# Moving the statistics of a first layer norm and a clamp into the first chunks' main stage

## The chip, the cores and the metric

The kernel runs on one core of a Trainium2 chip, as one program with five engines that take their instructions in order: TensorE (PE in the profile; its weight loads are PEld), VectorE (DVE), ScalarE (ACT), GpSimd (POOL) and SyncE (SP, which only issues transfers). Engines wait for one another by semaphores. The metric is the device time of one execution in microseconds (us), less is better.

## The reference

The input x has 8 batches of 1024 tokens with 128 features. Six modulation vectors per batch (shift, scale and gate for two blocks) come from `silu(c) @ wmod`; each gate is clamped away from zero: its sign times the larger of its absolute value and 0.25.

1. `h = layernorm(x) * (1 + ca) + sa`. This is the first norm: mean and variance over the 128 features of each token.
2. An attention-like block on h: two small dense layers with a tanh, two more with a relu give `x_trans`; softplus of a dense layer of it gives `delta`; then for 128 x 16 state entries `dA = exp(-celu(delta * A))`, weighed with C and summed, plus a second term from `delta * x_trans * B * C`. `x = x + ga * block(h)`.
3. A second norm, modulated by `cb` and `sb`, then a router over 8 experts (the largest logit wins, with its softmax probability as gate), the chosen expert's two-layer GELU network, and `x = x + gb * that`.

## The kernel before, in words

The 8192 tokens are 16 chunks of 512. The chunks pass through a software pipeline with 16 slots per chunk: every step of a chunk has a place in slots (negative ones lie under earlier chunks), given per engine by the tables `TENSOR_SLOTS`, `SCALAR_SLOTS`, `VECTOR_SLOTS` and `POOL_SLOTS`; `pipeline` sorts the steps of all chunks by these places and writes them out in that order. So the order on each engine is fixed, and a place says nothing of time: each instruction starts when the one before it on its engine lets it and its semaphores are there. After the chunks, the tokens stand grouped by expert in device memory and 72 tiles of 128 rows go through the experts; the change doesn't touch that part.

What a chunk does, with the names used below (line numbers are the profile's):

- **normed** (L925, VectorE): x minus mean, times reciprocal deviation, to `xn`; TensorE turns it (L659) into ps_2. Then h1 (ACT L514), z1 (PE L665), a1 (ACT L519), z2 (PE L669), th (DVE L937), three ScalarE steps for tanh, z3 (PE L679, L680), a3 (ACT L540), z4 (PE L684), **xt** (ACT L546), z5 (PE L688).
- **softplus in** (DVE L942), exp and log on ScalarE (L556, L560), **delta** (DVE L951), dx (DVE L957), zc (PE L692) for crep (ACT L552), zb (PE L698), **cb** (DVE L964), s (PE L703), y2 (DVE L973).
- the main stage: 16 blocks of 128 x 512. Six groups of two or three matmuls (PE L714) into three banks; on each an exp (ACT L568), then the **argument** (DVE L980), for each two blocks an exp of 1024 columns (ACT L575) and a product with crep on GpSimd (L1203, 8 per chunk), then sums on TensorE (L722). The matmuls of a group wait for the arguments of the blocks whose banks they take over.

Beside this, steps that run once are laid between the first chunks' steps. For the first norm, VectorE does per chunk four BN_STATS (L882, `ln1_stats`) and four BN_AGGR (L888, `ln1_moments`); the chunks are in four groups `LN1`, and per group there is one variance instruction (L894, `nve`), a log and an exp on ScalarE (L502, L507) and three small instructions of a Newton step (L901 to L903), after which `normed` of these chunks may run. The table `ln1_at` places the statistics. The clamp of the gate rows is five instructions (L838, L840 to L843) over 128 x 1024 numbers (`clamped(mod_r, ...)`), with `g_work` and `mod_r` in SBUF. Its result is first used at slot 43.82 of chunk 0 (`gate_rows`).

Of the kernel before, what the change touches and what calls it, by code (L numbers as in the profile page):

```python
# [34 lines left out]
NCH = T // CH  # L35
# [113 lines left out]
def build(nc, a, out):  # L149
    with ExitStack() as ctx:  # L150
        def sb(name, shape, dt=F32):
            return ctx.enter_context(nc.sbuf_tensor(name, shape, dt))
# [103 lines left out]
        step = sb("step", [P, 2, E - 1])  # L256
# [136 lines left out]

        POOL_W = tuple((k, q, q + 2) for k in range(NK) for q in (0, 2))
        SCORES, RANKS, COUNTS = 64, 128, 192
        LN1 = ((0, 1), (1, 2), (2, 6), (6, NCH))
        BATCHES = ((0, 1, 2), (3, 4, 5), (6, 7, 8), (9, 10, 11), (12, 13), (14, 15))
        BANK = (0, 1, 2) * 4 + (0, 1, 2, 0)
        CHUNKS = dict(total=NCH, slots=SLOTS, ring=2, loop_from=3, rounds=5, turns=(-3, NCH + 4))
# [10 lines left out]
        def load_ring(e, table, at, limit):  # L410

            _, values = nc.values_load_multi_w_load_instructions(
                table[0:1, bass.ds(at, RING)], engines=[e.engine], min_val=0, max_val=limit)
            return values
# [25 lines left out]
        def ln1_of(c):  # L440

            if not c.static():
                return len(LN1)
            return 1 + [lo <= c.n < hi for lo, hi in LN1].index(True)

# [45 lines left out]
        def _(e):  # L491
# [7 lines left out]
            def ln1_log(g):  # L499
                lo, hi = LN1[g]  # L500
                e.wait_ge(var_ready, g + 1)
                e.activation(lnv[:, lo * J:hi * J], nve[:, lo * J:hi * J], ACT.Ln, scale=-2.0).then_inc(var_log, 1)  # L502

            def ln1_exp(g):
                lo, hi = LN1[g]
                e.wait_ge(var_log, g + 1)
                e.activation(r0[:, lo * J:hi * J], lnv[:, lo * J:hi * J], ACT.Exp, scale=-0.5).then_inc(rstd_ready, 1)  # L507

            def chunk_steps(c):
# [91 lines left out]
                def probs():  # L601
# [7 lines left out]
                    h1=h1, a1=a1_, tanh_1=tanh_1, tanh_2=tanh_2, tanh_3=tanh_3, a3=a3_,  # L609
                    x_trans=x_trans, softplus_1=softplus_1, softplus_2=softplus_2, c_rep=c_rep,  # L610
                    x1=x1, ln_var2=ln_var2, rstd2=rstd2, h2=h2, probs=probs)
            ln1 = [(at + 0.5 * i, lambda g=g, step=step: step(g)) for g, at in enumerate((-36, -22, -15.5, -3.5))
                   for i, step in enumerate((ln1_log, ln1_exp))]
            pipeline(e, chunk_steps, once=[(-32.5, silu_exp)] + ln1, **CHUNKS)

# [200 lines left out]
        def _(e):  # L816
            steps = [0]

            def then(ins):

                steps[0] += 1
                ins.then_inc(setup_chain, 1)
                e.wait_ge(setup_chain, steps[0])
# [11 lines left out]
            def clamped(g, absolute, sign):  # L835

                return [
                    lambda: then(e.scalar_tensor_tensor(out=absolute, in0=g, scalar=-1.0, in1=g, op0=ALU.mult,  # L838
                                                        op1=ALU.max)),
                    lambda: then(e.tensor_scalar(absolute, absolute, 0.25, None, ALU.max)),  # L840
                    lambda: then(e.tensor_scalar(sign, g, 0.0, 2.0, ALU.is_ge, ALU.mult)),
                    lambda: then(e.tensor_scalar(sign, sign, -1.0, None, ALU.add)),
                    lambda: then(e.tensor_tensor(g, sign, absolute, ALU.mult))]  # L843
# [30 lines left out]
            def gate_copy(half):  # L874
                e.wait_ge(setup_p, half + 2)
                then(e.tensor_copy(mod_r[:, half * B // 2:(half + 1) * B // 2, :].rearrange("p b d -> p (b d)"),
                                   (ps_o, ps_x)[half][:, :]))
# [13 lines left out]
            def ln1_variance(g):  # L891
                lo, hi = LN1[g]
                e.wait_ge(norm_ready, hi)
                e.tensor_scalar(nve[:, lo * J:hi * J], moments[:, lo * J:hi * J, 1], EPS, -0.5, ALU.add, ALU.mult)\  # L894
                    .then_inc(var_ready, 1)

            def ln1_newton(g):
                lo, hi = LN1[g]
                at = slice(lo * J, hi * J)
                e.wait_ge(rstd_ready, g + 1)  # L900
                then(e.tensor_tensor(newton[:, at], r0[:, at], r0[:, at], ALU.mult))  # L901
                then(e.tensor_tensor(newton[:, at], newton[:, at], nve[:, at], ALU.mult))
                e.scalar_tensor_tensor(out=moments[:, at, 1], in0=newton[:, at], scalar=1.5, in1=r0[:, at],  # L903
                                       op0=ALU.add, op1=ALU.mult).then_inc(rstd_done, 1)

            setup = ([(-32.5, silu), (-31.5, columns), (-29, constants), (-28, padding)]
                     + [(-24 + 0.5 * h, lambda h=h: gate_copy(h)) for h in range(2)]
                     + [(-21 + 0.1 * i, step) for i, step in
                        enumerate(clamped(mod_t[:, 2, :], mod_g[:, 0, :], mod_g[:, 1, :]))]
                     + [(-7.5 + i, step) for i, step in  # L910
                        enumerate(clamped(mod_r[:, :, :], *(g_work[:, i, :].rearrange("p (b d) -> p b d", b=B)
                                                            for i in range(2))))])
            ln1_at = (-40, -27, -20, -19, -18, -17) + tuple(-15 + 1.2 * i for i in range(NCH - 6))
            setup += [(ln1_at[k] + 0.2 * i, lambda k=k, step=step: step(k)) for k in range(NCH)
                      for i, step in enumerate((ln1_stats, ln1_moments))]
            setup += [(ln1_at[hi - 1] + 0.5, lambda g=g: ln1_variance(g)) for g, (lo, hi) in enumerate(LN1)]
            setup += [(at, lambda g=g: ln1_newton(g)) for g, at in enumerate((-35, -21, -14.5, -2))]

            def chunk_steps(c):
                def normed():  # L920
# [371 lines left out]
```

## Time and profile before

| | |
|---|---|
| median of 3 runs | 751.85 us (750.49 to 752.8) |
| the profiled execution | 755.04 us, span 752.6 us |
| busy: PE, DVE, ACT, POOL | 621.4, 514.1, 505.1, 450.7 us |
| chain that ended last: PE, ACT, DVE, issue | 64%, 11%, 9%, 8% of the span |

The profile gives the busy time of each engine and, in the chain of waits, what each last instruction waited for, followed back in time. No engine is busy throughout, so a stage is read by its chain. The first 61 us are the setup and the front of chunk 0 and 1; from 60.79 us on (chunk 1's `delta`) the main stage of chunk 0 runs, until 89.73 us (chunk 2's `delta`), and from there one chunk takes about 31.1 us.

### The profile page before, as it was taken

How to read it: one execution, taken by the hardware profiler on the slowest of the kernel's cores; microseconds unless marked ns; L12 is line 12 of the kernel's file. 1: busy time of each engine (PE TensorE's matmuls, PEld its weight loads, DVE VectorE, ACT ScalarE, POOL GpSimd, SP SyncE). 2: the span in 40 equal slices, each digit the busy share in tenths (PEclk: the TensorE clock that was granted, in tenths of full speed). 3: DMA queues.
4: the chain of work that ended last, by engine and by line, in shares of the span. 5: the costliest groups of instructions: out<-in, count | busy, mean ns of one | idle time of the engine just before them, and what ended most of it. 6: DMA issues, size and time to landing. Idle time of an engine off the chain costs nothing.

```text
span 752.6 us, 12891 instructions
## 1 busy us (share of the span) xinstructions
PE 621.4 (83%) x3444; PEld 335.2 (45%) x3444; DVE 514.1 (68%) x1535; ACT 505.1 (67%) x995; POOL 450.7 (60%) x268
## 2 busy tenths in 40 slices
PE   2667789889898898998989988897675499999994
PEld 2321234233442334333333433332224498999993
DVE  3786776686867767577685776866645466876683
ACT  1327778787787878778787787876641366666662
POOL 0004565686776866768776686776873145755573
PEclk9969979898797988979888798896765699999997
DMA  8900000010010100101011010110101535444440
GB/s 271 351 23 1 0 1 0 1 42 30 15 42 0 42 18 24 42 0 42 1 41 42 0 42 0 43 42 1 43 21 64 140 110 144 135 122 125 121 122 6
DMA packets 25309, 43.48 MB, mean 58 GB/s; under 512 B 5676, under 2 KB 17711, under 8 KB 25152
## 3 DMA queue, kind: packets, MB, share of 16 engines
q1 hardware_dynamic: 18880, 26.32, 12.0%
q0 software_dynamic: 6400, 16.82, 6.2%
q8 instruction: 12, 0.20, 0.1%
q14 instruction: 17, 0.14, 0.1%
HBM read 24.74 MB, written 18.91 MB: 58 GB/s over the span
## 4 chain that ended last, share of the span: by engine, by line
PE 64%; ACT 11%; DVE 9%; issue 8%; POOL 3%; DMA 3%; SPq 1%; DVEq 0%; ACTq 0%; POOLq 0%
PE ps_d L714 14%; PE ps L798 8%; PE ps_o L722 5%; PE ps L679 4%; PE ps L703 4%; ACT u L568 3%; DVE u L980 3%; PE ps L680 3%; ACT u L575 3%; PE ps L669 2%; PE ps L665 2%; PE ps L688 2%; DMA rows<-row,slot 2%; PE ps_o L808 2%; PE ps L808 2%
## 5 line engine op out<-in xcount | busy, mean ns | idle before, releaser
L1203 POOL TENSOR_TENSOR u<-u,crep 128x1024 f32<-128x1024 f32 x128 | 302.1, 2365 | 192.8 <-ACT u L575 191.0
L980 DVE SCALAR_TENSOR_TENSOR u<-ps_d,a_pos,u 128x512 f32<-128x512 f32 x256 | 181.1, 746 | 102.4 <-ACT u L568 101.1
L568 ACT ACTIVATE u<-ps_d,a_neg 128x512 f32<-128x512 f32 x256 | 160.1, 686 | 61.5 <-PE ps_d L714 60.3
L714 PE MATMUL ps_d<-delta,consts 32*128 32x512 f32 x512 | 132.7, 751 | 38.7 <-DVE u L980 38.5
L575 ACT ACTIVATE u<-u 128x1024 f32<-128x1024 f32 x128 | 135.4, 1058 | 9.0 <-DVE u L980 8.2
L1223 POOL DMA_INDIRECT out_dram<-u x72 | 84.7, 1176 | 72.9 <-DVE u L1187 46.4
L627 ACT ACTIVATE u<-ps,x_in 128x128 f32<-128x128 f32 x288 | 82.4, 369 | 50.5 <-PE ps L798 48.0
L798 PE MATMUL ps<-u,x_in 128*128 128x128 f32 x576 | 78.2, 280 | 7.8 <-issue 6.5
L714 PEld LDWEIGHTS ps_d<-delta,consts 32*128 32x128 f32 x512 | 34.6, 211 | 107.6 <-DVE u L980 72.1
L1214 POOL DMA_INDIRECT rows<-row,slot x64 | 63.8, 997 | 28.0 <-issue 16.4
L798 PEld LDWEIGHTS ps<-u,x_in 128*128 128x128 f32 x576 | 71.7, 196 | 8.9 <-issue 7.3
L722 PE MATMUL ps_o<-u,hsel 128*32 128x512 f32 x512 | 71.2, 633 | 1.8 <-POOL u L1203 1.8
L1165 DVE COPY x_in<-ffn 128x644 f32 x72 | 35.8, 497 | 12.9 <-DVE u L1177 2.9
L1187 DVE TENSOR_TENSOR u<-u 128x128 f32<-128x128 f32 x72 | 21.1, 292 | 23.0 <-issue 20.7
L703 PE MATMUL ps<-cb,eighth 128*128 128x512 f32 x32 | 31.9, 1098 | 4.6 <-DVE cb L964 4.6
L679 PE MATMUL ps<-h1t,wf 128*128 128x512 f32 x32 | 31.1, 1072 | 0.3 <-issue 0.2
L620 ACT ACTIVATE u<-ps_d 128x128 f32<-128x128 f32 x72 | 21.1, 293 | 15.0 <-PE ps_d L790 15.0
L688 PE MATMUL ps<-xt,w 128*128 128x512 f32 x32 | 18.8, 670 | 14.9 <-ACT xt L546 14.9
L790 PE MATMUL ps_d<-consts,u 128*128 128x128 f32 x72 | 20.2, 280 | 12.8 <-DMA u<-rows 12.8
L1169 DVE COPY x_in<-ffn 128x512 f32 x72 | 30.4, 422 | 0.0
L722 PEld LDWEIGHTS ps_o<-u,hsel 128*32 128x32 f32 x512 | 10.4, 110 | 44.6 <-issue 36.0
L540 ACT ACTIVATE a<-ps,bf_all 128x512 f32<-128x512 f32 x16 | 11.0, 687 | 26.7 <-PE ps L680 20.9
(175 smaller groups left out, 1028.9 us busy)
## 6 DMA issues: line engine op xcount, KB each, us to landing
u<-rows SPq DMA_DIRECT2D x72, 192.5 KB, 2.5
ffn<-ffn_W_dram SPq DMA_DIRECT2D x2, 2048.0 KB, 19.6
x_in<-x_dram SPq DMA_DIRECT2D x1, 3584.0 KB, 13.6
rows<-pad SPq DMA_DIRECT2D x8, 192.5 KB, 5.4
out_dram<-u POOLq DMA_INDIRECT x72, 2.9
rows<-row,slot POOLq DMA_INDIRECT x64, 2.8
consts<-consts_dram SPq DMA_DIRECT2D x1, 760.0 KB, 4.9
x_in<-x_dram SPq DMA_DIRECT2D x2, 256.0 KB, 3.4
```

The costliest lines, as they stand in the source:

```text
L568: e.activation(u[:, k, qd, :], ps_d[BANK[i]][:, :], ACT.Exp, scale=a_neg[:, NK * qd + k:NK * qd + k + 1]).then_inc(e_ready, 1)
L575: e.activation(two, two, ACT.Exp, scale=-1.0, bias=1.0).then_inc(g_ready, 1)
L627: ins = e.activation(hid[:, t.q % 2, f, :], (ps_0, ps_1)[t.q % 2][:, f * P:(f + 1) * P], ACT.Gelu, bias=w1s[:, t.q % 4, F + f:F + f + 1])
L679: e.matmul(ps_1[:, :], wf1[:, 0, :], h1t[:, :], start=True, stop=False)
L703: e.matmul(ps_2[:, :], eighth[:, :], cb[:, :], start=True, stop=True).then_inc(s_ready, 1)
L714: e.matmul(ps_d[BANK[i]][:, :], sel[rows_of, i // NQ, :], delta[rows_of, c.q, :], start=True, stop=True).then_inc(rep_ready, 1)
L722: ins = e.matmul(ps_o[32 * qd:32 * qd + 32, :], hsel[:, NK * qd + k, :], u[:, k, qd, :], start=(k == 0), stop=(k == NK - 1))
L798: ins = e.matmul((ps_0, ps_1)[t.q % 2][:, f * P:(f + 1) * P], w1s[:, t.q % 4, f * P:(f + 1) * P], xst[:, t.q % 2, :], start=True, stop=True)
L980: e.scalar_tensor_tensor(out=u[:, k, qd, :], in0=ps_d[BANK[i]][:, :], scalar=a_pos[:, g:g + 1], in1=u[:, k, qd, :], op0=ALU.mult, op1=ALU. ...
L1203: e.tensor_tensor(u[:, k, q0:q1, :], u[:, k, q0:q1, :], crep[:, c.q, :].unsqueeze(1).broadcast_to([P, q1 - q0, CH]), ALU.mult)\
L1214: e.indirect_dma_start(rows, bass.IndirectOffsetOnAxis(ap=slot[:, c.q, j:j + 1], axis=0), row[:, c.q, j, :], None, bounds_check=last_row, ...
L1223: e.indirect_dma_start(out, bass.IndirectOffsetOnAxis(ap=xs[:, t.q, ROW - 1:ROW].bitcast(U32), axis=0), ys[:, t.q, :], None, bounds_check= ...
```

## The change

Two tables of places on VectorE and one on ScalarE move. The groups of the first norm become chunk 0, chunk 1, chunk 2 alone, and chunks 3 to 15 together (before: chunks 2 to 5, and 6 to 15). The statistics of chunks 3 to 15 are spread from slot -12.7 to 7.7 (before they were done by slot -4), the clamp of the gate rows goes from slots -7.5 to -3.5 to slots 5 to 16.2, and the last group's log, exp and Newton step from slots -3.5 to -2 to slots 10 to 11.5. No instruction is added or removed on any engine; TensorE, GpSimd and SyncE keep their order, and only the sizes of the variance, log, exp and Newton instructions change with the groups.

```
-        LN1 = ((0, 1), (1, 2), (2, 6), (6, NCH))
+        LN1 = ((0, 1), (1, 2), (2, 3), (3, NCH))
...
-            ln1 = [(at + 0.5 * i, lambda g=g, step=step: step(g)) for g, at in enumerate((-36, -22, -15.5, -3.5))
+            ln1 = [(at + 0.5 * i, lambda g=g, step=step: step(g)) for g, at in enumerate((-36, -22, -16.5, 10))
...
-                     + [(-7.5 + i, step) for i, step in
+                     + [(5 + 2.8 * i, step) for i, step in
...
-            ln1_at = (-40, -27, -20, -19, -18, -17) + tuple(-15 + 1.2 * i for i in range(NCH - 6))
+            ln1_at = (-40, -27, -19) + tuple(-12.7 + 1.7 * i for i in range(NCH - 3))
...
-            setup += [(at, lambda g=g: ln1_newton(g)) for g, at in enumerate((-35, -21, -14.5, -2))]
+            setup += [(at, lambda g=g: ln1_newton(g)) for g, at in enumerate((-35, -21, -15.5, 11.5))]
```

VectorE between the th of chunk 1 and the cb of chunk 0, before (`stats` and `moments` are the first norm's, `row` is the clamp's work space):

```order
L937 TENSOR_SCALAR th<-ps,smalls 128x512
L882 BN_STATS stats<-x_in 128x6 x4
L888 BN_AGGR moments<-stats 128x2 x4
L882 BN_STATS stats<-x_in 128x6 x4
L888 BN_AGGR moments<-stats 128x2 x4
L882 BN_STATS stats<-x_in 128x6 x4
L888 BN_AGGR moments<-stats 128x2 x4
L838 SCALAR_TENSOR_TENSOR row<-mod_r 128x1024
L964 SCALAR_TENSOR_TENSOR cb<-ps,smalls,crep 128x512
```

and now:

```order
L937 TENSOR_SCALAR th<-ps,smalls 128x512
L882 BN_STATS stats<-x_in 128x6 x4
L888 BN_AGGR moments<-stats 128x2 x4
L882 BN_STATS stats<-x_in 128x6 x4
L888 BN_AGGR moments<-stats 128x2 x4
L964 SCALAR_TENSOR_TENSOR cb<-ps,smalls,crep 128x512
```

One chunk's statistics and the first clamp instruction have left this place.

VectorE in chunk 0's main stage, from chunk 1's cb to chunk 2's delta, before:

```order
L964 SCALAR_TENSOR_TENSOR cb<-ps,smalls,crep 128x512
L980 SCALAR_TENSOR_TENSOR u<-ps_d,a_pos,u 128x512 x4
L925 TENSOR_SCALAR xn<-x_in,moments 128x128 x4
L980 SCALAR_TENSOR_TENSOR u<-ps_d,a_pos,u 128x512 x3
L942 TENSOR_SCALAR sp<-ps,smalls 128x512
L973 SCALAR_TENSOR_TENSOR y<-ps,mod_t,dx 128x512
L951 SCALAR_TENSOR_TENSOR delta<-ps,smalls,sp 128x512
```

and now, from the same cb on (the statistics of four chunks, L838, L840 and the variance stand ahead of it in this stage, between the arguments of the first three groups):

```order
L964 SCALAR_TENSOR_TENSOR cb<-ps,smalls,crep 128x512
L980 SCALAR_TENSOR_TENSOR u<-ps_d,a_pos,u 128x512 x2
L841 TENSOR_SCALAR row<-mod_r 128x1024
L901 TENSOR_TENSOR newton<-r 128x52
L902 TENSOR_TENSOR newton<-newton,nve 128x52
L903 SCALAR_TENSOR_TENSOR moments<-newton,r 128x52
L980 SCALAR_TENSOR_TENSOR u<-ps_d,a_pos,u 128x512 x2
L925 TENSOR_SCALAR xn<-x_in,moments 128x128 x4
L980 SCALAR_TENSOR_TENSOR u<-ps_d,a_pos,u 128x512 x2
L842 TENSOR_SCALAR row<-row 128x1024
L980 SCALAR_TENSOR_TENSOR u<-ps_d,a_pos,u 128x512
L942 TENSOR_SCALAR sp<-ps,smalls 128x512
```

Behind these stands L843, and then the y2 (L973) of chunk 1 and the delta (L951) of chunk 2. Clamp and Newton instructions now stand between the arguments.

ScalarE at the end of chunk 0's dense layers, before and now:

```order
L540 ACTIVATE a<-ps,bf_all 128x512
L546 ACTIVATE xt<-ps,smalls 128x512
L502 ACTIVATE lnv<-nve 128x16
L556 ACTIVATE sp<-sp 128x512
L507 ACTIVATE r<-lnv 128x16
```

```order
L540 ACTIVATE a<-ps,bf_all 128x512
L502 ACTIVATE lnv<-nve 128x4
L546 ACTIVATE xt<-ps,smalls 128x512
L507 ACTIVATE r<-lnv 128x4
L556 ACTIVATE sp<-sp 128x512
```

The log of the third group, which waits for VectorE's variance, now stands ahead of chunk 0's xt.

## Rows read from the trace of the kernel before

**Rows 1.** Busy time by stretch: start:end, length, busy per engine, PEclk, DMA.
```profile
60.79:89.73 28.94, 20.86 (x64) 5.26 (x66) 18.57 (x27) 23.46 (x34) 18.86 (x8) 0.88 0.00 1
```

**Rows 2.** Chain of waits before chunk 1's softplus: start, us, engine and what.
```profile
47.35 1.12 DVE row L838
...
48.49 0.76 DVE cb L964
...
58.68 0.76 DVE sp L942
```

**Rows 3.** Timeline, VectorE, 28 to 45 us: start, us, instruction, idle before.
```profile
28.80 0.84 DVE L882 BATCH_NORM_STATS2 stats<-x_in 128x6 f32<-128x128 f32 x4
...
29.56 1.10 DVE L925 TENSOR_SCALAR xn<-x_in,moments 128x128 f32<-128x128 f32 x4
...
30.57 0.37 DVE L888 BATCH_NORM_AGGREGATE moments<-stats 128x2 f32<-128x6 f32 x4
...
33.20 0.72 DVE L942 TENSOR_SCALAR sp<-ps,smalls 128x512 f32<-128x512 f32 x1
...
35.59 0.75 DVE L951 SCALAR_TENSOR_TENSOR delta<-ps,smalls,sp 128x512 f32<-128x512 f32 x1
...
43.73 0.86 DVE L882 BATCH_NORM_STATS2 stats<-x_in 128x6 f32<-128x128 f32 x4
```

**Rows 4.** The same timeline, ScalarE and TensorE.
```profile
29.24 0.69 ACT L546 ACTIVATE xt<-ps,smalls 128x512 f32<-128x512 f32 x1 [1.22 <-PE ps L684]
...
29.98 1.12 PE L688 MATMUL ps<-xt,w 128*128 128x512 f32 x2 [0.78 <-ACT xt L546]
...
36.39 2.08 PE L692 MATMUL ps<-xt,w3r 128*128 128x512 f32 x2 [4.84 <-DVE delta L951]
```

**Rows 5.** Timeline, VectorE, from 60 to 90 us.
```profile
60.79 0.75 DVE L951 SCALAR_TENSOR_TENSOR delta<-ps,smalls,sp 128x512 f32<-128x512 f32 x1 [0.70 <-ACT sp L560]
...
62.24 2.06 DVE L980 SCALAR_TENSOR_TENSOR u<-ps_d,a_pos,u 128x512 f32<-128x512 f32 x3
...
66.50 2.07 DVE L980 SCALAR_TENSOR_TENSOR u<-ps_d,a_pos,u 128x512 f32<-128x512 f32 x3 [2.20 <-ACT u L568]
...
71.31 2.07 DVE L980 SCALAR_TENSOR_TENSOR u<-ps_d,a_pos,u 128x512 f32<-128x512 f32 x3 [2.08 <-ACT u L568]
...
75.31 2.07 DVE L980 SCALAR_TENSOR_TENSOR u<-ps_d,a_pos,u 128x512 f32<-128x512 f32 x3 [1.28 <-ACT u L568]
...
79.32 3.39 DVE L925 TENSOR_SCALAR xn<-x_in,moments 128x128 f32<-128x128 f32 x4
...
87.62 0.75 DVE L942 TENSOR_SCALAR sp<-ps,smalls 128x512 f32<-128x512 f32 x1 [1.80 <-PE ps L688]
...
89.73 0.75 DVE L951 SCALAR_TENSOR_TENSOR delta<-ps,smalls,sp 128x512 f32<-128x512 f32 x1 [0.70 <-ACT sp L560]
```

**Rows 6.** Timeline, GpSimd, from 64 to 92 us.
```profile
64.82 2.35 POOL L1203 TENSOR_TENSOR u<-u,crep 128x1024 f32<-128x1024 f32 x1 [64.39 <-ACT u L575]
...
80.22 2.41 POOL L1203 TENSOR_TENSOR u<-u,crep 128x1024 f32<-128x1024 f32 x1 [0.41 <-ACT u L575]
...
84.54 4.82 POOL L1203 TENSOR_TENSOR u<-u,crep 128x1024 f32<-128x1024 f32 x2 [1.91 <-ACT u L575]
```

**Rows 7.** Line 925 within 80 to 83 us: count, ns min/median/max, starts.
```profile
L925 DVE TENSOR_SCALAR xn<-x_in,moments x3: 333/334/2377, 79.8 to 80.3; 128x128 f32<-128x128 f32 x3
```

**Rows 8.** Groups by line and shape, VectorE: count, busy us, mean ns.
```profile
L838 DVE SCALAR_TENSOR_TENSOR row<-mod_r 128x1024 f32<-128x1024 f32 x1 | 1.2, 1192 | 0.0
...
L843 DVE TENSOR_TENSOR mod_r<-row 128x1024 f32<-128x1024 f32 x1 | 1.2, 1219 | 0.0
...
L840 DVE TENSOR_SCALAR row<-row 128x1024 f32<-128x1024 f32 x1 | 0.7, 675 | 0.0
...
L894 DVE TENSOR_SCALAR nve<-moments 128x4 f32<-128x4 f32 x2 | 0.3, 170 | 0.1
```

**Rows 9.** TensorE by stretch: length, busy, granted clock (1.00 is 2.4 GHz).
```profile
36.00:44.00 8.00, 6.83 (x8) 0.50 0.43 94
```

## The prediction

> **What bounds the kernel now.** Neither the page's busy shares nor its chain of the whole run say what this change is worth, because it touches only the first 90 us. So I read the chain of waits there first, then the timelines of the engines it names, then busy time by stretch.
>
> The chain shows one place where the moved work itself stands on the path: it runs through the first clamp instruction on VectorE into chunk 0's cb, and from there, over TensorE and ScalarE, into chunk 1's softplus [rows 2]. From cb at 48.49 to that softplus at 58.68 are 10.2 us in which VectorE has no part of the path.
>
> The second place is earlier. The matmul z5 of chunk 0 began at 29.98 and took 1.12 us, so it was done at 31.10; VectorE's softplus, which reads it, began at 33.20, since statistics stood in front [rows 3, 4].
>
> After 60.79 us the limit is a circle: matmuls of a group on TensorE, exp on ScalarE, arguments on VectorE, and the next group's matmuls. Three arguments take 2.06 us; the next three begin 4.0 to 4.8 us after the last three did, and VectorE's idle time before them ends with ScalarE's exp [rows 5]. VectorE is busy 18.6 of the stage's 28.9 us, GpSimd 18.9 [rows 1]. So VectorE has some 10 us of holes there, but each is only about 2 us, and in it other small steps stand already.
>
> **What the front gains.** A chunk's statistics cost 0.84 + 0.37 = 1.2 us on VectorE; three arguments in a row 2.06, so such an instruction costs 0.67 when the next follows at once [rows 3, 5].
>
> - Chunk 0's xt. ScalarE's log of group 2 now stands ahead of it. Chunk 2's statistics begin 1.2 us before chunk 3's, at 27.6; `normed` of chunk 1 follows after 0.76 (28.80 to 29.56), at 28.4, and takes 1.0 (29.56 to 30.57); 0.37 of BN_AGGR and 0.17 of variance end at 29.95, and the log some 0.2 later (a small instruction, estimated like the variance) lets xt go: at 30.1 instead of 29.24 [rows 3, 4, 8]. This is a loss of 0.9.
> - softplus of chunk 0. xt to z5 takes 0.74, z5 1.12: ready at 32.0, and no statistics are in front: 32.0 instead of 33.20. From there to delta the trace has 2.11 us where nothing intrudes (87.62 to 89.73) [rows 5], so 34.1 instead of 35.59: 1.5 us gained.
> - cb of chunk 0. The statistics that began behind th at 43.73 begin at 42.2. Two chunks instead of three and no L838: 42.2 + 2.4 = 44.6 instead of 48.49, **3.9 us gained**. The 10.2 us to chunk 1's softplus stay as they are: what stands on VectorE in them now is cb, three and a half chunks' statistics and `normed`, under 6 us. Softplus at 54.8.
>
> **What is given back.** I go on with this number through the new order.
>
> - Between softplus and delta of chunk 1 stand a BN_AGGR, y2, and chunk 11's statistics: 0.67 + 0.3 + 0.67 + 1.2 = 2.8 us against the 2.1 that delta waits for anyway. **0.7 lost**; delta gains 3.2.
> - Between dx and the first argument stands chunk 12: **1.2 lost**. The first argument has gained 2.0, at 60.2.
> - Before the second group stand chunk 13 and L838, 1.2 + 1.2 [rows 8]. The hole there is 2.2 us (its idle time in [rows 5]): **0.2 lost**.
> - Before the third group: th and chunk 14, 1.9 us in a hole of 71.31 - 68.57 = 2.7. Nothing lost; ScalarE's exp covers it.
> - Before the fourth: cb and chunk 15, L840 and the variance: 0.7 + 1.2 + 0.7 + 0.2 = 2.8 us in a hole of 75.31 - 73.38 = 1.9: **0.8 lost**.
> - L841 and the Newton step, 0.7 + 3 x 0.2 = 1.3 us, delay only the group's last argument; the next group's matmuls wait for the one before it. L842, 0.7, stands before the last argument. Both I cost at nothing, as long as they run at their own speed.
> - Between softplus and delta of chunk 2 stand L843 and y2: 0.67 + 1.2 + 0.67 = 2.5 against 2.1: **0.4 lost**.
>
> Sum without GpSimd: 3.9 - 0.7 - 1.2 - 0.2 - 0.8 - 0.4 = 0.6 us gained at chunk 2's delta.
>
> **GpSimd.** The trace shows a wait that the moved work never met at its old place, where GpSimd had nothing to do (its first product starts at 64.82 [rows 6]). `normed` of chunk 3, four tensor_scalar of 0.33 us each from SBUF to SBUF, took 3.39 us at 79.32: one of the four began at 80.34, just after GpSimd's product at 80.22, took 2.38 us, and ended with it [rows 5 to 7]. L840, L841 and L842 are of this kind. GpSimd is busy in 65% of the stage; a product lasts 2.35, so an instruction that comes at any moment waits 0.65 x 1.2 = 0.8 us on average, three of them 2.3. Bounds: 0, if all three come in gaps, and 3 x 2.35 = 7.0. On the other side `normed` of chunk 3 falls to another moment: its loss of 2.3 becomes 0.8 on average, 1.5 gained. Together 0.8 lost.
>
> So the forecast: 0.6 - 0.8 = **0.2 us slower**. The loop behind it has the same instructions and no reserve against a late delta, so the difference is carried to the end. The profiled execution's 755.04 (752.6 of span and 2.4 around it) becomes 755.2; it lies 3.2 above the median of 751.85, and on that scale I predict **752.1 us**, no change that can be told.
>
> **Two SBUF inputs.** L838, L843 and the Newton step read two tensors from SBUF at once; no row of before shows such an instruction beside a GpSimd product. The nearest row is the tensor_scalar that waited [rows 7]; I let them run at their own time in the sum, since none has been seen to wait. The Trainium skill (SBUF — State Buffer, "Who interferes with whom") says that a VectorE instruction with two SBUF inputs waits for a GpSimd instruction that reads SBUF, and the other way about. By that rule the time is that of the first rival; the trace neither bears it out nor speaks against it.
>
> **Rivals.**
>
> 1. *Slower: the two long clamp instructions wait for GpSimd as the tensor_scalar did.* In before, the first product begins 64.82 - 62.24 = 2.6 us after the first argument, so now at 62.8, and ends at 65.2. L838 comes at 60.2 + 2.0 + 1.2 = 63.4 and waits 1.8, all of it before the second group. L843 comes at the end of the stage, in the two products that lie back to back over 4.82 us [rows 6]; there it meets one for certain and waits half of one, 1.2, in front of delta. 3.0 us more: 755.1. For it: GpSimd works through both places. Against it: the wait has been seen in the other kind of instruction only. It decides if L838 lasts over 2 us. A pile-up of all three tensor_scalar waits is the same mechanism in its worst case, to 758.
> 2. *Faster: the holes take the work.* None of L840 to L842 meets a product, nor does `normed`: 0.6 + 2.3 = 2.9 gained, 748.9. For it: the holes sum to 10 us, and the moved work in this stage to about as much (four chunks' statistics 4.8, the clamp 4.4, variance and Newton 0.8). Also TensorE: from 36 to 44 us its granted clock was 0.50, that is 1.2 GHz, after it had waited 4.84 us for delta [rows 4, 9]; a matmul of 512 columns took 2.08 there against 1.12 before. The pause shrinks by 2.4 us (xt 0.9 later, delta 1.5 earlier). If the clock stays at 2.4 GHz, three such matmuls on the path to cb (zc, z1, z2) give 2.9 more: 746. Against it: TensorE still stands still for over 2 us, and the fourth and last holes are too small by the rows.
> 3. *Nothing moves at the front*, because xt waits longer than worked out, for VectorE's variance: the front's 3.9 shrink by what chunk 2's statistics are late. There is 1.2 us of reserve before softplus gains nothing, and cb's gain of 2.4 by fewer instructions stays. This costs at most 1.5: 753.6, within the slower end of the first case.
>
> **Numbers.** No change, the forecast: 0.42, with its own range of 749.6 to 754.1. That is 0.3%, 2.3 us, to either side, about what a measurement of this kernel can tell from no change. The first rival: 0.32. The second: 0.24; the third, 0.02, lies in both halves. Slower by over 0.3%: 0.33; faster: 0.25. For 8 in 10 the range leaves out the worst pile-up and most of the clock's extra: 748.5 to 756.
>
> **What would show it.** Right: cb of chunk 0 begins 3 to 4 us earlier, softplus of chunk 0 at about 32; chunk 2's delta within 2 us of 89.7. Each of L838 to L843 shows by its duration whether it waited: 1.2 and 0.7 us, or that plus up to 2.4. The statistics between softplus and delta of chunk 1 stand before delta with no idle time ahead of it. Wrong: an L838 or L843 of over 2 us (then the first rival), a stage between the two deltas as short as 28.9 us (then the second), or a chunk time in the loop other than 31.1 us, for which I have no reason.

## The result, and the profile after

The change made the kernel slower: 759.61 us (median of 20 runs, 753.02 to 763.09) against 752.83 for the kernel before on the same chips (20 runs, 750.49 to 756.57). The ratio is 1.0064, 95% interval 1.0043 to 1.0085, about 4.8 us (the two medians lie 6.8 us apart, the means of the runs 5.3; everything below goes by the ratio). The forecast was 752.1, its range ended at 756.0. The profiled execution took 760.67 us, its span 758.7 against 752.6.

First, the time by stretch, in the kernel after: from chunk 0's delta to chunk 1's, to chunk 2's, to chunk 3's (columns as in [rows 1]).

```profile
34.06:56.09 22.03, 15.86 (x28) 5.16 (x28) 15.47 (x84) 7.38 (x12) 0.00 (x0) 0.73 0.23 52
56.09:95.83 39.74, 30.58 (x76) 7.81 (x74) 34.87 (x70) 25.54 (x38) 19.09 (x8) 0.62 0.00 1
95.83:124.77 28.94, 24.73 (x102) 9.21 (x102) 19.99 (x47) 23.16 (x35) 18.46 (x8) 0.88 0.00 1
```

Chunk 1's delta, the end of the first line, is 4.7 us earlier than before (60.79 in [rows 5]). The second line is the stage of [rows 1]: 39.74 us instead of 28.94, so the 4.7 gained turn into 6.1 lost. The third line has no moved work in it; at 28.94 us it is shorter than the same chunk before (31.2, from 89.73 to 120.94) and gives 2.3 back. From there on a chunk takes 30.9 to 32.7 us in either kernel (not always the 31.1 said of before); the later deltas lie 3.8 to 6.5 us behind those of before, and the span ends 6.1 behind. So the loss is in one stage, and there two columns stand out: VectorE is busy 34.87 us instead of 18.57, part of it the work moved there, and TensorE's granted clock is 0.62 instead of 0.88.

Second, VectorE in the kernel after, the rows that answer to [rows 3, 5] and the moved instructions.

```profile
31.95 0.75 DVE L942 TENSOR_SCALAR sp<-ps,smalls 128x512 f32<-128x512 f32 x1 [2.19 <-PE ps L688]
...
43.50 0.72 DVE L964 SCALAR_TENSOR_TENSOR cb<-ps,smalls,crep 128x512 f32<-128x512 f32 x1
...
53.30 0.75 DVE L942 TENSOR_SCALAR sp<-ps,smalls 128x512 f32<-128x512 f32 x1 [3.77 <-PE ps L688]
...
56.09 0.72 DVE L951 SCALAR_TENSOR_TENSOR delta<-ps,smalls,sp 128x512 f32<-128x512 f32 x1
...
58.70 2.04 DVE L980 SCALAR_TENSOR_TENSOR u<-ps_d,a_pos,u 128x512 f32<-128x512 f32 x3
...
61.84 2.83 DVE L838 SCALAR_TENSOR_TENSOR row<-mod_r 128x1024 f32<-128x1024 f32 x1
64.71 2.07 DVE L980 SCALAR_TENSOR_TENSOR u<-ps_d,a_pos,u 128x512 f32<-128x512 f32 x3
...
72.43 2.79 DVE L840 TENSOR_SCALAR row<-row 128x1024 f32<-128x1024 f32 x1
...
76.44 1.40 DVE L980 SCALAR_TENSOR_TENSOR u<-ps_d,a_pos,u 128x512 f32<-128x512 f32 x2
77.76 0.69 DVE L841 TENSOR_SCALAR row<-mod_r 128x1024 f32<-128x1024 f32 x1
78.48 2.28 DVE L901 TENSOR_TENSOR newton<-r 128x52 f32<-128x52 f32 x1
...
82.49 3.13 DVE L925 TENSOR_SCALAR xn<-x_in,moments 128x128 f32<-128x128 f32 x4
...
91.88 0.75 DVE L942 TENSOR_SCALAR sp<-ps,smalls 128x512 f32<-128x512 f32 x1 [2.40 <-PE ps L688]
92.54 2.59 DVE L843 TENSOR_TENSOR mod_r<-row 128x1024 f32<-128x1024 f32 x1
...
95.83 0.74 DVE L951 SCALAR_TENSOR_TENSOR delta<-ps,smalls,sp 128x512 f32<-128x512 f32 x1
```

Four of the moved instructions last much longer than at their old place: L838 2.83 instead of 1.19, L840 2.79 instead of 0.67, L843 2.59 instead of 1.22 [rows 8], and the Newton step's L901, on only 52 columns, 2.28. (In before, on 40 columns, L901 took 0.19.) Together they last 7.2 us longer. The profile counts that time as busy: a wait of this kind shows in the duration, and in no idle column.

Third, GpSimd in the kernel after, the products beside these four and beside `normed` (L925).

```profile
61.25 2.34 POOL L1203 TENSOR_TENSOR u<-u,crep 128x1024 f32<-128x1024 f32 x1 [60.82 <-ACT u L575]
...
72.33 2.34 POOL L1203 TENSOR_TENSOR u<-u,crep 128x1024 f32<-128x1024 f32 x1 [1.02 <-ACT u L575]
78.35 2.34 POOL L1203 TENSOR_TENSOR u<-u,crep 128x1024 f32<-128x1024 f32 x1 [3.68 <-ACT u L575]
83.08 2.46 POOL L1203 TENSOR_TENSOR u<-u,crep 128x1024 f32<-128x1024 f32 x1 [2.39 <-ACT u L575]
...
91.68 2.37 POOL L1203 TENSOR_TENSOR u<-u,crep 128x1024 f32<-128x1024 f32 x1 [1.00 <-ACT u L575]
```

Each of the four began shortly after a product did, and ended about one run of its own behind the product's end. L838: 61.25 + 2.34 = 63.59, and 1.1 later, at 64.67, it ends. L840: 74.67 and 0.55. L901: 80.69 and 0.07. L843: 94.05 and 1.08. L841 at 77.76 came between two products and took 0.69.

Fourth, TensorE in the same stage of the kernel after.

```profile
56.86 2.07 PE L692 MATMUL ps<-xt,w3r 128*128 128x512 f32 x2 [0.53 <-DVE delta L951]
...
62.52 1.13 PE L669 MATMUL ps<-a,wl 128*128 128x512 f32 x2
66.83 2.08 PE L714 MATMUL ps_d<-delta,consts 32*128 32x512 f32 x6 [3.19 <-DVE u L980]
...
76.58 2.08 PE L703 MATMUL ps<-cb,eighth 128*128 128x512 f32 x2 [2.71 <-DVE cb L964]
78.59 2.07 PE L714 MATMUL ps_d<-delta,consts 32*128 32x512 f32 x4
...
84.30 2.08 PE L714 MATMUL ps_d<-delta,consts 32*128 32x512 f32 x4
...
90.71 1.13 PE L688 MATMUL ps<-xt,w 128*128 128x512 f32 x2 [0.78 <-ACT xt L546]
...
92.76 1.13 PE L714 MATMUL ps_d<-delta,consts 32*128 32x512 f32 x6
```

TensorE stood still for 3.19 us until the second group's arguments, which L838 had delayed, were there, and its next matmuls ran at half speed: the group of six at 66.83 took 2.08 us, the one at 92.76 took 1.13, that is 1.2 instead of 2.4 GHz. After another pause, of 2.71 us, behind L840 and cb, it goes on like that until about 88 us. But not all of the low clock comes behind these waits: it was low at the start of the stage already (0.53 from 56.09 to 62.50, where the first matmul takes 2.07; before had 1.00 in as long a stretch). The chain of waits of the kernel after runs through both.

```profile
61.92 2.76 DVE row L838
...
66.83 2.13 PE ps_d L714 x6
...
72.51 2.72 DVE row L840
...
76.58 2.08 PE ps L703 x2
...
92.54 2.60 DVE mod_r L843
```

So there were two suspects in this stage: the waits for GpSimd, and TensorE's clock.

### The profile page after: what moved, and what is told of

Its sections match the earlier page's. It is cut to its first block, busy times and chain, and to the rows that moved or that the text cites. A ratio compares the mean times of both kernels' runs of the same rounds, so it can differ in the third digit from the quotient of the medians.

```text
span 758.7 us, 12891 instructions
## 1 busy us (share of the span) xinstructions
PE 629.8 (83%) x3444; PEld 337.8 (45%) x3444; DVE 520.4 (69%) x1535; ACT 505.5 (67%) x995; POOL 450.5 (59%) x268
## 4 chain that ended last, share of the span: by engine, by line
PE 64%; ACT 10%; DVE 9%; issue 8%; POOL 3%; DMA 3%; SPq 1%; DVEq 0%; ACTq 0%; POOLq 0%
PE ps_d L714 13%; PE ps L798 8%; PE ps_o L722 5%; PE ps L679 4%; PE ps L703 4%; ACT u L568 3%; PE ps L680 3%; DVE u L980 3%; ACT u L575 2%; PE ps L688 2%; PE ps L669 2%; PE ps L665 2%; PE ps_o L808 2%; PE ps L808 2%; PE ps_x L808 2%
## 5 line engine op out<-in xcount | busy, mean ns | idle before, releaser
L714 PE MATMUL ps_d<-delta,consts 32*128 32x512 f32 x512 | 137.8, 778 | 38.3 <-DVE u L980 38.0
L790 PE MATMUL ps_d<-consts,u 128*128 128x128 f32 x72 | 20.3, 281 | 12.7 <-DMA u<-rows 12.7
```

The lines of the kernel that those rows point to most:

```text
L714: e.matmul(ps_d[BANK[i]][:, :], sel[rows_of, i // NQ, :], delta[rows_of, c.q, :], start=True, stop=True).then_inc(rep_ready, 1)
```

## The experiments

Each was timed beside the kernel before, 6 to 12 runs each; ratios are to it, with their 95% interval. The changed kernel's own 1.0064 is the result's and was not timed again beside them. A profile shows a single execution; behind chunk 15's delta, where no edit reaches, these executions took 248.5 to 252.2 us, so profiles are compared by stages and not by their spans. The expectations give the theories letters; in words they were: the loss is the clamp's waits; or the loss comes from the other work in the stage and from TensorE's clock; or the waits cost mostly by way of the clock, so that each of two cures takes nearly all of the loss; or the two are independent and their gains add up.

**1. The clamp back in front, the rest of the change kept.**

```
-                     + [(5 + 2.8 * i, step) for i, step in
+                     + [(-7.5 + i, step) for i, step in
```

> The changed kernel with the clamp of the gate rows back at its old place in the front; only the statistics are moved. Theory A (waits for GpSimd: in the changed kernel the four long clamp instructions that waited lost 1.6 + 2.1 + 1.4 us, and a Newton instruction 2.1): most of the loss goes, the stage from chunk 1's delta to chunk 2's delta falls from 39.7 to 33 us or less, and the time comes to 751 to 754. Theory B (too much VectorE work in small holes, whether it waits or not): five instructions of 4.4 us leave a stage into which 10 us had been put, so less than half of the 10.8 us comes back: stage about 35 us, time 756 to 757, no better than the kernel before. Theory C (TensorE's clock at 1.2 GHz in the stage is what costs) makes the stage's granted clock the thing to look at: 0.62 in the changed kernel, 0.88 before; the time follows it.

0.9999 [0.9979, 1.0019]: the loss is gone, but nothing is gained either. The stage of this kernel:

```profile
55.74:88.59 32.85, 26.22 (x70) 6.88 (x74) 23.16 (x65) 23.34 (x36) 18.42 (x8) 0.69 0.00 1
```

Chunk 1's delta comes 5.1 us earlier than before, and the stage behind it takes 3.9 longer, though the clamp isn't in it: the clock is 0.69 there. Neither Newton's L901 (0.20) nor `normed` (1.11) waited; the variance (L894, a tensor_scalar from SBUF to SBUF) did, again beside a product:

```profile
71.01 1.76 DVE L894 TENSOR_SCALAR nve<-moments 128x52 f32<-128x52 f32 x1
```

**2. The clamp alone moved late, in the kernel before.**

```
-                     + [(-7.5 + i, step) for i, step in
+                     + [(5 + 2.8 * i, step) for i, step in
```

> The kernel before with only the clamp moved into chunk 0's main stage; the statistics stay in the front. Theory A: the three long waits come with the clamp, so L838 to L843 show durations of 2 us and more, and the time is 755 to 757 although cb of chunk 0 starts 1.2 us earlier. Theory B: 4.4 us of work in holes that sum to 10 us, and 1.2 us won at the front: 751 to 753. Theory C: clock of the stage below 0.8 if it is slower.

1.0021 [0.9993, 1.0049], which doesn't tell a small loss from none. The reason stands in its timelines. VectorE:

```profile
60.51 1.21 DVE L838 SCALAR_TENSOR_TENSOR row<-mod_r 128x1024 f32<-128x1024 f32 x1
...
84.11 3.02 DVE L843 TENSOR_TENSOR mod_r<-row 128x1024 f32<-128x1024 f32 x1
```

and GpSimd:

```profile
61.11 2.83 POOL L1203 TENSOR_TENSOR u<-u,crep 128x1024 f32<-128x1024 f32 x1 [60.68 <-ACT u L575]
```

Without statistics around it, L838 came before the first product and kept its 1.21 us; the product lasted 2.83 instead of 2.35, some 0.5 more, while L838 ran on to 61.72. So whoever begins first goes on, and the other waits. Of the three long waits expected, one came. Of the four that waited in the changed kernel, L840 lost 0.6 here (1.31) and L843 1.8; the clock was 0.89. The same table line costs little or much by where the products happen to lie.

**3. Five one-input reductions in the clamp's places.**

```
-                     + [(5 + 2.8 * i, step) for i, step in
-                        enumerate(clamped(mod_r[:, :, :], *(g_work[:, i, :].rearrange("p (b d) -> p b d", b=B)
-                                                            for i in range(2))))])
+                     + [(5 + 2.8 * i, lambda i=i, n=n: then(e.tensor_reduce(
+                         g_work[:, 0, i:i + 1], mod_r[:, :, :].rearrange("p b d -> p (b d)")[:, 0:n], AX.X, ALU.max)))
+                        for i, n in enumerate((1024, 560, 560, 560, 1024))])
```

> The changed kernel with the five clamp instructions replaced, at the same places, by five reductions that read one tensor from SBUF and write one column, of the same lone lengths (about 1.1, 0.6, 0.6, 0.6, 1.1 us); the gates are then not clamped. VectorE has the same work at the same places, but only the Newton step and the normed of chunk 3 are left that could wait for GpSimd. Theory A: none of the five lasts over 1.3 us, the stage falls from 39.7 to about 34 us, and the time to 753 to 755. Theory B: nothing changes, 759 to 760. Theory C: time follows the clock of the stage, 0.62 now.

0.9984 [0.9964, 1.0004]. VectorE, a reduction in L838's place and the Newton step in this kernel:

```profile
63.03 1.19 DVE L910 TENSOR_REDUCE row<-mod_r 128x1 f32<-128x1024 f32 x1
...
76.91 2.24 DVE L901 TENSOR_TENSOR newton<-r 128x52 f32<-128x52 f32 x1
```

The reductions have the clamp's own durations (1.19 to 1.21 and 0.72 to 0.73) and none waited, though three of the five ran wholly beside a product; the Newton step and `normed` (3.13) still waited, and the variance a little (1.13). So the clamp's work at these places costs nothing that can be told (0.9984 here, 0.9999 in experiment 1, where that work lies in the front); its waiting costs 1.0064 - 0.9984 = 8.0 thousandths, 6 us. (With the two intervals put together as independent: 5.1 to 10.9.) The stage had a clock of 0.69 here as in experiment 1.

**4 and 5. Four spare matmuls on TensorE, in the changed kernel and in before.** Their result, in a bank that nothing reads then, is not used.

```
-            pipeline(e, chunk_steps, once=[(-32, columns)]
+            pipeline(e, chunk_steps, once=[(-32, columns)] + [(at, lambda: e.matmul(ps_x[:, :], ident, consts[:, 0:CH], start=True, stop=True)) for at in (-15, -8, 3.8, 8.5)]
```

> The changed kernel with four spare matmuls of 128 x 512 into a bank that nobody reads then, where TensorE stood idle: before zc of chunk 0, before s of chunk 0, and before the third and after the fourth group of the main stage's matmuls. They add no wait to other engines unless they run into the next matmul. Theory C (clock): the stage's granted clock goes from 0.62 to 0.8 or more, the matmuls of 2.08 us in it fall to 1.1, and the time to 753 to 756 though L838, L840, L843 still wait as long. Theories A and B: 759 to 761, the stage as long as before or a little longer by the spare matmuls themselves.

> The control for the spare matmuls: the same four in the kernel before. The changed kernel with them came to 0.998 of the kernel before, so they took back about 6 us there. Theory D (the low clock is made by the change: the waits stretch the stage, TensorE stands idle and falls to 1.2 GHz): before has a clock of 0.88 in the stage already, so the spare matmuls can give little, 0.996 to 1.001 (front at 0.68 to be won, up to 2 us). Theory E (spare matmuls help any kernel of this kind by as much): 0.992 or less, and then they do not show what the change did.

In the changed kernel 0.9984 [0.9967, 1.0002], in before 0.9958 [0.9938, 0.9978]. The stage of the changed kernel with them, and its L838:

```profile
55.42:92.55 37.13, 26.42 (x78) 7.13 (x78) 35.25 (x71) 25.53 (x38) 18.91 (x8) 0.82 0.00 1
```
```profile
61.18 2.84 DVE L838 SCALAR_TENSOR_TENSOR row<-mod_r 128x1024 f32<-128x1024 f32 x1
```

The waits are as long as without them (2.84, 2.80, 2.29, 3.01), but the clock is 0.82 instead of 0.62, the stage 2.6 us shorter, and the whole 8.0 thousandths faster (5.3 to 10.7). Part of that lies ahead of the stage: the stretch from chunk 0's delta to chunk 1's took 19.81 us instead of 22.03. The kernel before gains 4.2 by the same four matmuls. In its stage, where the clock stood at 0.88 already, it gains only 0.65 us:

```profile
61.25:89.54 28.29, 23.26 (x75) 6.71 (x78) 16.37 (x27) 23.38 (x35) 18.38 (x8) 0.88 0.00 1
```

and 2.1 more in the next chunk. In the stage `normed` of chunk 3 no longer met a product (1.11 instead of 3.39), so the gain may in part be a missed wait. The changed against the old kernel, both with spare matmuls: 0.9984 - 0.9958, 2.6 thousandths slower (-0.1 to 5.3).

**6. Experiments 3 and 4 together.**

```
+ the reductions of experiment 3
+ the four spare matmuls of experiment 4
```

> The changed kernel with both: the five one-input reductions in place of the clamp (gates not clamped) and the four spare matmuls. With the changed kernel (1.006), the reductions alone (0.998) and the spare matmuls alone (0.998) it makes a square. Theory D (the waits cost mainly through the clock, so either cure takes most of it): the two together bring little more than each, 0.996 to 0.998. Theory F (waits and clock cost independently, about 6 us each): 0.990, 746 to 747.

0.9955 [0.9935, 0.9975]. With the clock held up, the clamp's waits cost 0.9984 - 0.9955 = 2.9 thousandths (0.2 to 5.6), 2.2 us, against 6 without. The two cures don't add up to 16 thousandths (8 and 8), but to 11; the ratio is nearer to the 0.996 to 0.998 of the one expectation than to the 0.990 of the other. The stage with the reductions, without spare matmuls (experiment 3) and with them:

```profile
57.27:90.74 33.47, 26.55 (x74) 6.97 (x74) 30.74 (x71) 23.79 (x36) 18.87 (x8) 0.69 0.00 1
```
```profile
53.82:87.48 33.66, 24.31 (x70) 6.71 (x70) 30.68 (x70) 23.46 (x35) 18.90 (x8) 0.85 0.00 1
```

The clock rose from 0.69 to 0.85, and the stage got no shorter; L901 (2.25) and `normed` (3.15) still waited in it. What the spare matmuls gave here lies ahead of it: 18.87 us from chunk 0's delta to chunk 1's instead of 22.03. So by the stages of these single executions the clamp's waits cost 6.3 us without spare matmuls (39.74 to 33.47) and 3.5 with them (37.13 to 33.66), and the spare matmuls give 2.6 beside the waits and nothing without them.

**9. Experiments 1 and 4 together** (the clamp in front, and spare matmuls).

```
-                     + [(5 + 2.8 * i, step) for i, step in
+                     + [(-7.5 + i, step) for i, step in
...
+ the four spare matmuls of experiment 4
```

> The changed kernel with the clamp at its old place and the four spare matmuls: only the statistics moved, clock held. Without the spare matmuls it came to 1.000 of the kernel before, with a stage of 32.9 us at a clock of 0.69. Theory D (what is left there is the clock): 0.993 to 0.995, the 3 us that the spare matmuls gave the kernel before and 1 to 2 more of the 5 us won at the front. If the statistics in the holes cost by themselves what the front won: 0.996, the same as the kernel before with spare matmuls.

0.9926 [0.9902, 0.9950]. The clock of the stage is up, and none of clamp, Newton step and `normed` waits in it (the variance does, 1.76, as in experiment 1):

```profile
56.32:86.60 30.28, 23.31 (x74) 6.72 (x78) 23.17 (x66) 23.48 (x36) 18.47 (x8) 0.89 0.00 1
```

Against experiment 1 that is a gain of 7.3 thousandths by the same four matmuls, as large as in the changed kernel, though no clamp waits here; 2.6 us of it are in the stage (32.85 to 30.28). Against experiment 4 it is 5.8 by the waits alone (2.8 to 8.8), and this time not much less than without spare matmuls (1.0064 - 0.9999 = 6.5). So by this pair the two causes do nearly add up, and by experiments 3, 4 and 6 they overlap by 5.1, with an uncertainty of some 4 for either; how far they overlap in the whole time stays open.

**7, 8 and 10. A version after these findings.** The clamp and the Newton step of chunks 3 to 6 stand behind cb in front, before GpSimd has begun; of the stage's holes each gets at most one chunk's one-input statistics; a fifth group's Newton step comes a chunk later. Experiments 8 and 10 are one kernel: this one and three spare matmuls, at -15, 3.8 and 8.5.

```
-        LN1 = ((0, 1), (1, 2), (2, 3), (3, NCH))
+        LN1 = ((0, 1), (1, 2), (2, 3), (3, 7), (7, NCH))
...
-            ln1 = [(at + 0.5 * i, lambda g=g, step=step: step(g)) for g, at in enumerate((-36, -22, -16.5, 10))
+            ln1 = [(at + 0.5 * i, lambda g=g, step=step: step(g)) for g, at in enumerate((-36, -22, -16.4, -5.1, 33.9))
...
-                     + [(5 + 2.8 * i, step) for i, step in
+                     + [(-5.5 + 0.3 * i, step) for i, step in
...
-            ln1_at = (-40, -27, -19) + tuple(-12.7 + 1.7 * i for i in range(NCH - 3))
+            ln1_at = (-40, -27, -19, -13, -12, -6.7, -6.3, 3.6, 6, 9.3, 11, 14, 19.6, 27, 30, 30.4)
...
-            setup += [(at, lambda g=g: ln1_newton(g)) for g, at in enumerate((-35, -21, -15.5, 11.5))]
+            setup += [(at, lambda g=g: ln1_newton(g)) for g, at in enumerate((-35, -21, -15.5, -4, 35.6))]
```

> A version drawn from the runs so far: cb of chunk 0 stands right behind th of chunk 1, the clamp and a Newton step for chunks 3 to 6 lie in the front behind cb, where GpSimd has nothing to do, nothing stands between softplus and the first argument of chunks 1 and 2, and the statistics of chunks 7 to 15 (one input, no wait) stand one by one in the holes of the main stages of chunks 0 and 1. Theory A/D (waits and what they do to the clock): the front is 6 to 8 us shorter than before, the stage 29 to 31 us, and the time 746 to 750 (0.992 to 0.997). If statistics alone in the holes cost as much as in the run with the clamp early (stage 32.9 at a clock of 0.69), no more than 2 us are left: 0.997 to 1.0.

> The same with three spare matmuls, before zc of chunk 0, before the third and after the fourth group of the main stage. If the clock is what is left to be won: 2 to 3 us below the version without them, 0.988 to 0.994. If the clock of the stage is already near 0.88 there, no difference.

> The fastest version so far again, for its interval and for a second profile: 0.986 was measured with an interval of 0.9825 to 0.9901. If that holds, 0.984 to 0.989 again.

0.9931 [0.9907, 0.9955] without spare matmuls, 0.9863 [0.9825, 0.9901] and 0.9883 [0.9847, 0.9920] with them: all beat the kernel before and the changed one. With spare matmuls they take some 9 to 10 us less than the kernel before. The main stage without them:

```profile
51.13:82.63 31.50, 28.02 (x71) 7.47 (x74) 22.02 (x68) 23.69 (x35) 18.11 (x8) 0.62 0.00 1
```

and with them, in experiment 10:

```profile
50.66:77.37 26.71, 21.68 (x75) 6.21 (x78) 22.02 (x68) 23.38 (x35) 18.11 (x8) 0.94 0.00 1
```

VectorE and GpSimd did the same in both, to the hundredth; neither line holds a wait for GpSimd of the clamp, the Newton step or `normed` (1.10 and 1.11). The stage is 4.8 us shorter, and TensorE's clock is 0.94 instead of 0.62. Not all of this can be put down to the spare matmuls. Without them, the first matmul behind chunk 1's delta took 2.08 us, and so on until 73.7 us; in experiment 10 it took 1.12. But in the profile of experiment 8, the same kernel in its longest execution (749.41 us), it took 2.07 too. There a spare matmul came at 59.33, and from 61.12 on matmuls took 1.13 for some 15 us; yet `normed` then met a product (3.40), and the stage took 30.01 us at a clock of 0.78, only 1.5 less than without spare matmuls. In the whole time they gave 6.8 and 4.8 thousandths.

## Why the prediction was wrong

**The front was right in its steps.** Softplus of chunk 0 came at 31.95 (forecast 32.0), cb at 43.50 (44.6), softplus of chunk 1 at 53.30 (54.8), the first argument at 58.70 (60.2). The third rival, that nothing moves there, fell. The statistics in front of chunk 1's delta and of the first argument cost what was written: both have no idle time ahead. The second group's arguments came at 64.71, 1.8 earlier than before, as the steps gave it, but by two errors that cancel: the front was 1.5 better than forecast, and L838 waited 1.6 between. Of the 1.5, 1.1 are there at th (40.47): z2 in front of it took 1.12 instead of 2.08, a part of the second rival's clock term.

**The step that failed first** is "I let them run at their own time in the sum, since none has been seen to wait". L838, L843 and L901 have two inputs in SBUF (L838 and L901 the same tensor twice, so that the profile names one), and all three waited for the product under way: 2.83, 2.59 and 2.28. The nearest row was a tensor_scalar that waited [rows 7], and the kind of the instruction was taken for a reason against, where the trace only had no case. The Trainium skill (SBUF — State Buffer, "Who interferes with whom") says that an instruction with two SBUF inputs contends with a GpSimd instruction that reads SBUF, that a tensor_scalar can, too, where the first to issue keeps the shared ports and the other is blocked outright, and that a reduction never does on trn2. The trace now agrees on each point, by the durations above and by the reductions of experiment 3; the product of 2.83 us in experiment 2 shows that the first keeps them with two inputs as well.

**The waits of tensor_scalar were averaged where they could be placed.** Three at 0.8 made 2.3; in the trace L840 waited 2.1, L841 and L842 not at all, near the same sum. But the credit of 1.5 for `normed` never came (3.13 after, 3.39 before), and L840 stood in the smallest of the holes, where all of its wait is on the path.

**A term was missing: TensorE's clock in the stage.** The prediction used the clock for the second rival alone, for the better and at the front. By its steps without GpSimd, the fourth group's arguments begin at 75.31 - 1.0 = 74.3, chunk 2's softplus at 86.6 and its delta at 89.1. The profile after has 76.44, 91.88 and 95.83. So 2.1 us were lost up to the fourth group (L840 stands right before), 3.1 between there and softplus, and 1.5 between softplus and delta (L843): 6.7 in all. In the middle part every step of the chain but xt is a group of matmuls. Seven follow one another from 76.58 to 90 at some 2 us each; they sum to 13.9 us, and those of before to 7.7; half of the difference falls into time in which TensorE stood still in before, where the chain runs through `normed` (3.39). So by this account the profiled execution lost 3.6 us by waits in front of the path's instructions and 3.1 along slow matmuls. That doesn't mean that fast ones would have given 3.1 back: beside them L901 and `normed` waited, and in experiment 6, at a clock of 0.85, the stage was no shorter for it. The whole times agree that the clock has a part, without fixing its size: of 6.4 thousandths, 2.6 remain when spare matmuls hold the clock up in both kernels, and 3.8 (0.4 to 7.2) go.

**The rivals.** The first, that the two long clamp instructions wait for GpSimd, had the mechanism and the side right, at 755.1, 3.3 us over the median of before, and a chance of 0.32; the ratio makes it 4.8 us. Its price for the two, 3.0 us, was near what they waited (1.6 and 1.4), but it left out the Newton step, L840's place and the clock. The second asked for a stage of 28.9 us; it had 39.74. What it said of the holes held at best for instructions that don't wait: with statistics alone in them the stage took 26.71 us in experiment 10, but 31.50 in experiment 7.

**The change without the clamp's waits** comes to 0.9984 in experiment 3 and 0.9999 in experiment 1, which is the forecast of no change, but not by its sum: the 4 to 5 us gained at the front are lost again in the stage, which took 33.47 and 32.85 us, at a clock of 0.69. The spare matmuls give 2.6 of this back in experiment 9 and nothing in experiment 6, so the clock alone doesn't explain it; the waits of L901 and `normed` in the one, of the variance in the other, and the statistics in the holes weren't told apart.

**Open:** what each single wait costs, since the four were never taken away one by one; how far waits and clock overlap in the whole time; why the clock is low at the start of the stage in some executions and not in others; why the next chunk is shorter after a long stage. The 20 runs of the changed kernel lie 10 us apart, those at 753 to 755 with a mean clock of 0.865 and those above 760 with 0.849 to 0.854; what decides it from one execution to the next was not tried.

## What to carry to other kernels

Before work is laid into another engine's stage, sort it by instruction: statistics, reductions and what has an input in PSUM lasted no longer here beside GpSimd's products and may go there; what has two inputs in SBUF (the same tensor twice counts), and a tensor_scalar from SBUF to SBUF, is put where GpSimd is idle, or is charged up to a whole product. Fit it hole by hole and not by the sum of the holes. And ask of each stretch which clock TensorE will have in it: work that adds pauses on another engine may cost more by slower matmuls, and a few matmuls that compute nothing may give some of it back, as far as no wait elsewhere then sets the time.

## What the runs showed of the hardware

- A VectorE instruction on 128 x 52 numbers lasted 2.28 us beside a GpSimd product, and 0.20 without one (experiment 1). The wait goes by the product's rest, not by the size of what waits: a tensor_scalar of 52 columns lasted 1.76 in experiment 1, one of 1024 columns 2.79.
- The loser can be GpSimd: its product of 2.35 us took 2.83 where L838 had begun 0.6 us before it, and 2.56 beside L842 in the changed kernel.
- Spare matmuls on an engine that looks like the busiest (83% of the span) made every kernel faster in which they were tried, by 2.9 to 8.0 thousandths: the kernel before by 4.2, the rearranged one by 6.8 and 4.8. Where the gain lies differs: with the reductions (2.9, 0.1 to 5.7) it was ahead of the stage and not in it.
